# Attention steps of two heads and one key tile, with denominators in 32-column tiles of TensorE

**Profile.** The page is one execution under the profiler, slowest core; times in us unless marked ns, Lnnn a source line. Parts: engine busy times, 40 slices in busy tenths (PEclk is TensorE's granted clock), DMA queues, the critical chain, the costliest instruction groups (busy, mean ns, idle before and its releaser), DMA issues.

```text
span 890.6 us, 14448 instructions; the slowest of 8 cores (881.8 to 890.6 us)
## 1 busy us (share of the span) xinstructions
PE 763.5 (86%) x4512; PEld 259.3 (29%) x4512; DVE 560.1 (63%) x998; ACT 616.9 (69%) x652; POOL 194.1 (22%) x232
## 2 busy tenths in 40 slices
PE   0931988999999999998757958999999999999855
PEld 0410433333333333332212312333333333333322
DVE  6276733466666666688783757676666667656374
ACT  1044874888888888888647656888888888888432
POOL 1120010101110101111463233233233233321031
PEclk9975999999999999999979888999999999999997
DMA  8999272525252413164556343333144333423113
GB/s 232 320 267 119 54 119 60 113 69 93 66 97 87 91 42 48 28 151 124 162 165 172 48 66 42 77 78 77 21 83 77 78 70 55 83 44 113 48 25 118
DMA packets 104459, 86.42 MB, mean 97 GB/s; under 512 B 80448, under 2 KB 90688, under 8 KB 104384
## 3 DMA queue, kind: packets, MB, share of 16 engines
q0 software_dynamic: 45104, 45.63, 25.5%
q1 hardware_dynamic: 59280, 39.87, 17.6%
HBM read 68.69 MB, written 8.39 MB: 87 GB/s over the span
## 4 chain that ended last, share of the span: by engine, by line
PE 69%; DVE 10%; DMA 8%; issue 6%; ACT 2%; POOL 1%; SPq 1%; DVEq 1%; ACTq 0%; POOLq 0%
PE PS L1079 23%; PE PS L1024 23%; PE PS L1015 13%; PE PS L950 3%; DMA x2T<-yr 3%; DMA wst<-wmod 3%; DMA wtf<-tern 2%; PE PS L963 2%; PE PS L973 1%; PE PS L1094 1%; PE PS L1164 1%; DVE rt L733 1%; DVE x2T L643 1%; DVE ot L732 1%; POOL wop L448 1%
## 5 line engine op out<-in xcount | busy, mean ns | idle before, releaser
L574 ACT ACTIVATE pr<-PS,negB 128x1024 bf16<-128x1024 f32 x512 | 537.9, 1111 | 148.6 <-PE PS L1016 132.8
L1024 PE MATMUL PS<-pr,vv 128*64 128x512 bf16 x1024 | 261.0, 388 | 7.4 <-DVE rt L733 7.4
L1026 PE MATMUL PS<-pr,onesb 128*64 128x512 bf16 x1024 | 261.1, 388 | 0.0
L1024 PEld LDWEIGHTS PS<-pr,vv 128*64 128x64 bf16 x1024 | 98.0, 110 | 158.5 <-issue 94.4
L1026 PEld LDWEIGHTS PS<-pr,onesb 128*64 128x64 bf16 x1024 | 98.0, 110 | 0.0
L732 DVE COPY ot<-PS 64x512 f32<-64x512 f32 x64 | 43.7, 683 | 70.4 <-PE PS L1026 70.1
L1015 PE MATMUL PS<-q_st,kA 64*128 64x512 bf16 x256 | 76.9, 380 | 3.6 <-ACT pr L574 3.2
L1015 PE MATMUL PS<-q_sw,kB 64*128 64x512 bf16 x256 | 78.3, 387 | 0.4 <-ACT pr L574 0.4
L1016 PE MATMUL PS<-q_st,kA 64*128 64x512 bf16 x256 | 78.4, 387 | 0.0
L1016 PE MATMUL PS<-q_sw,kB 64*128 64x512 bf16 x256 | 77.3, 381 | 0.0
L401 POOL TENSOR_TENSOR gsq<-gpr,halfc 128x1 f32<-128x1 f32 x32 | 18.6, 581 | 204.8 <-DVE gpr L705 204.5
(11 more groups left out here) (156 smaller groups left out, 957.6 us busy)
## 6 DMA issues: line engine op xcount, KB each, us to landing
wst<-wmod POOLq DMA_DIRECT2D x32, 512.0 KB, 4.7
wst<-wmod SPq DMA_DIRECT2D x16, 512.0 KB, 19.9
x<-x POOLq DMA_DIRECT2D x16, 512.0 KB, 5.3
out<-x SPq DMA_DIRECT2D x16, 512.0 KB, 2.9
wq<-wq POOLq DMA_DIRECT2D x24, 256.0 KB, 5.8
xt<-x SPq DMA_DIRECT2D x8, 512.0 KB, 12.0
xt<-x POOLq DMA_DIRECT2D x8, 512.0 KB, 10.1
q_sw<-q_st SPq DMA_DIRECT2D x64, 64.0 KB, 2.3
```

The source lines that it names most:

```text
L574: a.activation(pr[:, s % 7, :], bank2(2 * (s % 3)), AF.Exp, bias=negB[:, c:c + 1], scale=0.125).then_inc(s_exp, 1)
L1024: t.matmul(PS[0:64, 6, :], vv[:, j + 8 * h, 2 * p + hd, :], pr[:, s % 7, c], start=a, stop=z)
L1026: ins = t.matmul(PS[64:128, 6, :], onesb[:, 0:64], pr[:, s % 7, c], start=a, stop=z)
```

**Old kernel.**

| | us |
|---|---|
| measured, median of 3 runs | 893.47 (893.41 to 893.55) |
| the profiled execution | 892.2 |
| its span on the slowest core (all cores 881.8 to 890.6) | 890.6 |
| TensorE matmul busy | 763.5 (86%) |
| ScalarE busy | 616.9 (69%) |
| VectorE busy | 560.1 (63%) |
| GpSimd busy | 194.1 (22%) |

**Reference program.**

```python
mod = (_silu(L0_c) @ L0_wmod).reshape(L0_c.shape[0], 6, 1, -1)
sa, ca, ga, sb, cb, gb = (mod[:, 0], mod[:, 1], mod[:, 2], mod[:, 3], mod[:, 4], mod[:, 5])
h = _layernorm(x, axis=-1) * (1 + ca) + sa
# attention of h (its own layer norm first): q, k, v of 16 heads x 64
scores = jnp.einsum('bhqd,bhkd->bhqk', q * scale, k * scale)
weights = jax.nn.softmax(scores.astype(jnp.float32), axis=-1).astype(scores.dtype)
out = jnp.einsum('bhqk,bhkd->bhqd', weights, v)
x = x + ga * (out.transpose(0, 2, 1, 3).reshape(b, s, HEADS * DIM_HEAD) @ Wo)
h = _layernorm(x, axis=-1) * (1 + cb) + sb
x = x + gb * ternary_linear(h)      # rows scaled to +-127 and rounded, weights -1, 0, 1
```

**Change tried.** A step becomes both heads of the pair with one key tile: the two row tiles hold the two heads, as keys and queries come out of their projections, so nothing is moved (`kall` holds the keys of all tokens, and `move_q`, `move_k` and their buffers go). The value products of the two heads are two column tiles of 64, with different exponentials as moving operands. The denominators leave `pv`: once in eight steps `dn` makes them in four column tiles of 32 (two heads x even and odd steps) in bank 7, and VectorE transposes and adds them (`denominators`, `normalise`). Head outputs are taken out once in 16 steps instead of 8. The exponentials have 11 buffers instead of 7. Norm products are made once in two head-blocks, for two key blocks and one query block together, and the table of filling units, the loads and the tail are laid out anew (the last two are not shown).

```diff
+    NR = 11
     x2T = sb("x2T", [128, 4, FC, 512], BF16, 0)
     wtf = sb("wtf", [128, FC, D], BF16, 0)
-    kA = sb("kA", [128, NP, 1024], BF16, 32)
-    kB = sb("kB", [128, NP, 1024], BF16, 48)
+    kall = sb("kall", [128, NP, S], BF16, 32)
+    gt1 = sb("gt1", [128, 512], F32, 64)
+    gt2 = sb("gt2", [128, 512], F32, 66)
+    row5 = sb("row5", [128, 512], F32, 68)
+    sqb = sb("sqb", [128, 512], BF16, 74)
+    sqc = sb("sqc", [128, 512], BF16, 75)
...
+    prs = [sb(f"pr{i}", [128, 1024], BF16, 104 + 2 * i if i < 7 else (124, 128, 134, 72, 138)[i - 7])
+           for i in range(NR + 1)]
...
-    kst0 = sb("kst0", [128, 4, 512], BF16, 140)
...
+    def pr(s):
+
+        return prs[s % NR + (s % NR == 10 and s >= 208)]
...
-            def move_q(g):
-                sy.dma_start(q_sw[hi, g % 2, :], q_st[lo, g % 2, :]).then_inc(d_swq[g % 2], 16)
-                sy.dma_start(q_sw[lo, g % 2, :], q_st[hi, g % 2, :]).then_inc(d_swq[g % 2], 16)
...
-            def move_k(p, b, src, sm):
-
-                c = slice((b % 2) * 512, (b % 2 + 1) * 512)
-                if b < 2:
-                    sy.dma_start(kA[lo, p, c], src[lo, :]).then_inc(sm, 16)
-                    sy.dma_start(kB[lo, p, c], src[hi, :]).then_inc(sm, 16)
-                else:
-                    sy.dma_start(kB[hi, p, c], src[lo, :]).then_inc(sm, 16)
-                    sy.dma_start(kA[hi, p, c], src[hi, :]).then_inc(sm, 16)
...
+    for h in range(65):
+        for pos in (-1, 0, 1):
+            u = ("D", h - 1, 0) if pos < 0 else (FX, FY)[pos].get(h)
+            if u and u[1] >= 0:
+                IDX[(h, pos)] = len(PLACE)
+                PLACE[u] = (h, pos)
...
+    for h in range(2, 61, 2):
+        NGAP[h] = 8 + len(NGAP)
...
-                if s >= 7:
-                    a.wait_ge(s_pv, s - 6)
+                if s >= NR:
+                    a.wait_ge(s_pv, s - NR + 1)
+                    if (s - NR) % 8 == 0:
+                        a.wait_ge(s_fp, done("D", (s - NR) // 8))
                 c = s // 16 % 4
-                a.activation(pr[:, s % 7, :], bank2(2 * (s % 3)), AF.Exp,
+                a.activation(pr(s)[:, :], bank2(2 * (s % 3)), AF.Exp,
...
+                e = h // 2 + 1
+                qc = nq[:, e % 2:e % 2 + 1]
                 v.wait_ge(s_np, NGAP[h] + 1)
-                if len(units) == 2:
+                if h < 28:
                     v.reduce_max(nrm[:, :], PS[:, 6, :], AX.X).then_inc(s_nm, 1)
                     v.wait_ge(s_nm, NGAP[h] + 1)
-                    for src, col in zip((lo, hi), cols):
-                        v.tensor_copy(col[lo, :], nrm[src, :])
-                        v.tensor_copy(col[hi, :], nrm[src, :])
+                    v.tensor_copy(qc[lo, :], nrm[hi, :])
+                    v.tensor_copy(qc[hi, :], nrm[hi, :])
+                    if h % 4 == 2:
+                        key_max((h + 2) // 4)
+                    else:
+                        v.tensor_copy(ksv[lo, :], nrm[lo, :])
...
+                guard(e)
+
+            def head_out(n):
+
+                v.wait_ge(s_pv, 16 * n + 16)
+                v.tensor_copy(ot[:, :], PS[:, 6, :]).then_inc(s_o, 1)
+
+            def denominators(a):
+
+                v.wait_ge(s_fp, done("D", a))
+                v.transpose(rt[:, 0, :], PS[:, 7, :]).then_inc(s_fe, 1)
+                v.drain()
+                if a % 2 == 0:
+                    v.tensor_copy(dsum[:, :], rt[:, 0, 0:512:32])
+                else:
+                    v.tensor_tensor(dsum[:, :], dsum[:, :], rt[:, 0, 0:512:32], ALU.add)
 
             def normalise(n):
                 p, qb = seg(n)
-                v.wait_ge(s_o, 2 * n + 2)
-                v.reciprocal(ru[:, :], rt[:, n % 2, 0:512:32])
-                v.drain()
-                v.tensor_copy(rt[:, (n + 1) % 2, :].rearrange("p (b c) -> p b c", c=32),
+                v.drain()
+                for q in (0, 32, 64, 96):
+                    v.tensor_copy(dsw[q:q + 32, :], dsum[q ^ 32:(q ^ 32) + 32, :])
+                v.drain()
+                v.tensor_tensor(dsw[:, :], dsum[:, :], dsw[:, :], ALU.add)
+                v.drain()
+                v.reciprocal(ru[:, :], dsw[:, :])
+                v.drain()
+                v.tensor_copy(rt[:, 1, :].rearrange("p (b c) -> p b c", c=32),
                               ru[:, :].unsqueeze(2).broadcast_to([128, 16, 32]))
                 v.drain()
-                v.transpose(rt[:, n % 2, :], rt[:, (n + 1) % 2, :])
-                v.drain()
-                v.tensor_tensor(attn[qb][:, p, :], ot[:, n % 2, :], rt[:, n % 2, :], ALU.mult
+                v.transpose(rt[:, 0, :], rt[:, 1, :])
+                v.drain()
+                v.tensor_tensor(attn[qb][:, p, :], ot[:, :], rt[:, 0, :], ALU.mult
                                 ).then_inc(s_at, 1)
...
-                else:
-                    head_out(h - 1)
+                if h >= 2 and h % 2 == 0:
+                    head_out(h // 2 - 1)
+                if h >= 1:
+                    denominators(h - 1)
                 if h in NGAP:
                     norm_out(h)
                 evacuate(h, 0)
+                if 28 <= h < 32:
+                    ternary(2 * (h - 28))
                 if h >= 2 and h % 2 == 0:
                     normalise(h // 2 - 1)
-                for n in MODS.get(h, ())[:1]:
+                    evacuate(h, 1)
...
             def qk(s):
-                g, hd, j = s // 16, (s // 8) % 2, s % 8
-                p, n, b = seg(g)[0], g % 2, 2 * (s % 3)
+                g, j, b = s // 16, s % 16, 2 * (s % 3)
+                p, n = seg(g)[0], g % 2
                 e = slice(j * 128, (j + 1) * 128)
-                if s % 16 == 0:
-                    if g == 0:
-                        t.wait_ge(d_k0, 128)
-                    elif g < 16 and g % 2 == 0:
-                        t.wait_ge(d_kk, 128 * p)
-                    t.wait_ge(d_swq[n], 32 * (g // 2 + 1))
-                if hd == 0:
-                    ke, qe = kA[0:64, p, e], q_st[0:64, n, :]
-                    ko, qo = kB[64:128, p, e], q_sw[64:128, n, :]
-                else:
-                    ke, qe = kB[0:64, p, e], q_sw[0:64, n, :]
-                    ko, qo = kA[64:128, p, e], q_st[64:128, n, :]
-                t.matmul(PS[:, b, :], ke, qe, start=True, stop=True)
-                t.matmul(PS[:, b + 1, :], ko, qo, start=True, stop=True,
-                         tile_position=(64, 0)).then_inc(s_qk, 1)
+                if j == 0 and g > 1:
+                    t.wait_ge(s_fe, done("Q", g))
+                t.matmul(PS[:, b, :], kall[0:64, p, e], q_st[0:64, n, :], start=True, stop=True)
+                t.matmul(PS[:, b + 1, :], kall[64:128, p, e], q_st[64:128, n, :],
+                         start=True, stop=True, tile_position=(64, 0)).then_inc(s_qk, 1)
 
             def pv(s):
-                p, hd, j = seg(s // 16)[0], (s // 8) % 2, s % 8
-                for h in range(2):
-                    c = slice(512 * h, 512 * h + 512)
-                    a, z = (j == 0 and h == 0), (j == 7 and h == 1)
-                    t.matmul(PS[0:64, 6, :], vv[:, j + 8 * h, 2 * p + hd, :], pr[:, s % 7, c],
-                             start=a, stop=z)
-                    ins = t.matmul(PS[64:128, 6, :], onesb[:, 0:64], pr[:, s % 7, c],
-                                   start=a, stop=z)
-                ins.then_inc(s_pv, 1)
+                p, j = seg(s // 16)[0], s % 16
+                t.matmul(PS[0:64, 6, :], vv[:, j, 2 * p, :], pr(s)[:, 0:512],
+                         start=(j == 0), stop=(j == 15))
+                t.matmul(PS[64:128, 6, :], vv[:, j, 2 * p + 1, :], pr(s)[:, 512:1024],
+                         start=(j == 0), stop=(j == 15)).then_inc(s_pv, 1)
+
+            def dn(a):
+
+                t.wait_ge(s_fe, done("D", a) - 1)
+                for r in range(4):
+                    for q in range(4):
+                        c = slice(512 * (q // 2), 512 * (q // 2) + 512)
+                        ins = t.matmul(PS[32 * q:32 * q + 32, 7, :], onesb[:, 0:32],
+                                       pr(8 * a + 2 * r + q % 2)[:, c],
+                                       start=(r == 0), stop=(r == 3))
+                ins.then_inc(s_fp, 1)
 
...
-                t.wait_ge(s_o, h)
+                t.wait_ge(s_o, h // 2)
                 t.wait_ge(s_sqr, SQN[h])
...
+                if h < 28:
+                    t.matmul(PS[0:32, 6, :], onesb[:, 0:32], sqx[:, :], start=True, stop=True)
+                    t.matmul(PS[32:64, 6, :], onesb[:, 0:32], sqb[:, :], start=True, stop=True)
+                    ins = t.matmul(PS[64:128, 6, :], onesb[:, 0:64], sqc[:, :],
                                    start=True, stop=True)
...
                         pv(8 * h - 1)
-                    fill(h, 0, range(0, 3))
+                        dn(h - 1)
                 elif b == 1:
-                    fill(h, 0, range(3, 5))
                     norm(h)
-                    fill(h, 0, range(5, 8))
```

(196 more changed lines are left out.)

147 lines of the change are left out of this document (52 added, 95 removed).

**Outcome.** New time over old: 1.0329, so slower.

| | before | after |
|---|---|---|
| median, us | 893.51 (893.41 to 893.60) | 923.50 (920.20 to 924.39) |
| ratio to before | 1 | 1.0329, 95% interval 1.0304 to 1.0354 |
| span of the profiled execution, slowest core, us | 890.6 | 921.8 |
| TensorE matmul busy on core 0, us (span of core 0) | 763.5 (890.6) | 726.9 (917.4) |
| VectorE busy on core 0, us | 560.1 | 597.7 |

The change made the kernel 3.3% slower. TensorE is busy 37 us less on core 0 and still ends 27 us later, so it idles 63 us more. The chain of waits that ended last is now 45% TensorE and 26% VectorE, against 69% and 10% before.

The account below looks back on a forecast made before the run. TensorE was taken to bound the main loop. Terms of -55, -5, +7, +8 and -3 us made -48 us, and with some head-output waits gone, about 843 us, 8 times in 10 between 822 and 872.

Parts of the forecast that it names:

- Four narrow tiles overlap: In the denominator products, four narrow column tiles run at once, so a group of 16 takes 4 x 0.215 = 0.86 us.
- TensorE's work in the loop falls by 53 us: Main loop: overlapping products save 55 us, fewer norm products 5 us; one more shape change a head-block costs 7 us.
- The shared bank leaves 0.1 to 0.2 us unhidden in each of 64 head-blocks (eight steps), 8 us in all.: In bank 7, the 0.72 us transpose of denominators before the next filling stays mostly hidden, costing some 8 us.
- Some waits for head outputs would go: Some waits for head outputs go; no separate size given, counted between the sum of -48 us and about 843 us.
- The strongest way to the other side: Narrow denominator products run at the pace of pairs or weight loads, 1.7 us a group: about 903 us; slower 0.07.
- 3 us would be gained at the start: At the start, removing the moves of queries and keys, which were not ending waits, gives 3 us.

**Why the prediction was wrong.**

The prediction was 843 us, faster; the kernel took 923.5 us against 893.5, 3.3% slower. Its sum priced TensorE's products well and VectorE badly: it took one hand-over to VectorE as nearly hidden and left VectorE's new operations out.

The main cause is that the change laid VectorE's in-order work onto TensorE's path, in two ways. The denominators share one PSUM bank (7) with the filling units, the projections that TensorE does between the attention steps, so a filling can't start until VectorE has transposed the denominators; and VectorE was given new small operations that add 38 us to its busy time and make it late at just that hand-over. Four kernels show the sizes; in the right column the denominator products write into the bank of the value sums, and all but the change itself serve for timing alone, as they don't make the block's denominators:

| | denominators in the filling bank | filling bank free of them |
|---|---|---|
| new small VectorE operations kept | 923.5 us (the change) | 882.4 us |
| new small VectorE operations left out | 884.7 us | 858.5 us |

With both edits, the filling bank freed and the small operations left out, the kernel took 858.5 us, 4% less than before the change. What TensorE does in the main loop, on one core of each:

| | loop, us | busy | idle | granted clock |
|---|---|---|---|---|
| before | 682 | 642 | 40 | 0.98 |
| the change | 706 | 600 | 106 | 0.95 |
| the change with both edits | 642 | 581 | 61 | 0.98 |

So of the 64 us that both edits take out of the loop, 45 us are waits of TensorE, and 19 us are the same products at a higher clock.

Point by point:

- *Four narrow tiles overlap.* Right: 16 products of 32 columns took 0.98 us to the next product, at 2.4 GHz, against 0.97 us by the sum with its change of shape. The Trainium skill (TensorEngine Tiling (Array Packing), Key Properties) says that a change of tiling mode drains TensorE; the trace agrees, with 0.32 us instead of 0.21 us for the first product after a change.
- *TensorE's work in the loop falls by 53 us* (products, norms and changes of shape together). Right in mechanism: with both edits, where the clock is as before, TensorE was busy 581.4 us in the loop against 642.0 us, 61 us less (over the whole execution 708.0 us against 763.5 us, 55.5 us less).
- *The shared bank leaves 0.1 to 0.2 us unhidden in each of 64 head-blocks (eight steps), 8 us in all.* This step failed. It took the transpose for one that starts at once. VectorE works in program order and often had evacuations, modulation sums and layer norm work ahead of it: fillings waited 52.7 us for the transpose on core 0, the denominator products over 20 us more for the bank, and in one place TensorE stood for 3.69 us because VectorE was 3.2 us late with a gate and a sum. With the denominators out of that bank and all work kept, the kernel took 41 us less, where the sum had 8 us.
- *VectorE's new operations.* They were missing from the sum. Four partition-shifted copies and an addition in each of 32 normalisations and the folding of the key maxima hold VectorE for some 50 us, 38.1 us of it the copies; with them left out its busy time fell by 38.4 us, as some other operations grew longer, and the kernel took 38.8 us less. With the shared bank each microsecond of VectorE's busy time thus cost about a whole one; short pauses between these operations are not counted in it. Added to the kernel before, the same operations gave 30.9 us of busy time and 18.0 us of run time, 0.58 us each; with the bank freed, taking them out gave 23.9 us for 36.9, 0.65 each. So VectorE was about half on the path already, and the shared bank put nearly all of it there. (TensorE waited 36 us for VectorE in the loop before the change; the prediction took the loop for nearly all TensorE.)
- *Some waits for head outputs would go, and, unsaid, TensorE would run at the clock of before.* In the change they went (31 us before, under 3 us after), but other waits for VectorE took their place, 80 us in all against 36 us; with both edits TensorE waited 30 us for head outputs again. The clock was also lower behind long waits: after the 3.69 us wait seven products of 512 columns took 3.10 us at a granted clock of 0.51, the 1.2 GHz level, where seven at 2.4 GHz took 1.67 us. From 300 to 450 us, where gates and modulation sums fall together, the mean clock is 0.90, against 0.99 before and 0.99 with both edits, as these lines of the stretch view show (the clock is the third number from the end; kernel before, change, both edits):

```profile
300.00:450.00 150.00, 140.07 (x900) 46.34 (x898) 106.87 (x190) 121.45 (x116) 29.23 (x41) 0.99 0.41 98
```

```profile
300.00:450.00 150.00, 121.51 (x775) 37.44 (x784) 104.58 (x209) 105.59 (x101) 31.71 (x41) 0.90 0.28 69
```

```profile
300.00:450.00 150.00, 135.47 (x961) 41.55 (x958) 110.96 (x179) 129.76 (x124) 43.82 (x50) 0.99 0.39 95
```

- *The strongest way to the other side* (slower than before) was put as narrow products that don't overlap, about 903 us. The time did end on the other side, but not by that way.
- *3 us would be gained at the start.* Missed: in the median of the eight cores the main loop's first exponential came at 147.5 us before, at 149.4 us in the change and at 151.6 us with both edits. No run shows why.

What stays open: with both edits the kernel is still 15 us above the forecast. Some 7 us of it are the start, 4 us later in the median where 3 us were to be gained. In the loop TensorE idled 61 us against 40 us before: 30 us for head outputs, as before, 11 us for transposed activations (`qT`, one buffer now instead of two), 12 us for VectorE's emptying of the filling bank and 8 us for ScalarE. The waits for `qT` fall in the last eight of 64 head-blocks, which took 88 us, against 77 us before; no run put the second buffer back, so that this causes it is argued, not shown. Nor does a run show whether the waits for head outputs come from the order of products that was used to free the bank. That ScalarE's wait for the denominator products, which comes with its ring of 11 buffers, costs nothing is shown: with it taken away, the kernel took 923.5 us.

The Trainium skill (TensorEngine Tiling (Array Packing), section PSUM Bottleneck) says that tiling speeds up TensorE but not the emptying of PSUM, which may then be the bottleneck. The runs agree, but it was not the time of the emptying that grew (64 transposes out of PSUM were busy 45.6 us, against 46.0 us before): TensorE's work fell by 61 us, and the lateness of VectorE at one bank, with the small operations that it got beside it, took more than that back.

**What to carry to other kernels.**

Before work is moved to free the busiest engine, list who must empty each PSUM bank, and read from the timeline what stands in that engine's program order ahead of the hand-over; the price is the lateness, not the 0.7 us of the operation. Count the small operations of the side engine too: here, with two engines in step through one bank, each microsecond of VectorE's busy time cost about one of the kernel, and about 0.6 without that bank. A wait of TensorE is paid twice if the clock falls behind it, as after the wait of 3.69 us, which cost 1.4 us more.

**What was not expected of the hardware.**

Tiny copies of VectorE can wait for GpSimd. Four copies of 32x16 elements take 0.70 us as a rule (0.17 us each); here, in the changed kernel, VectorE and GpSimd together:

```profile
467.75 5.67 DVE L739 COPY dsw<-dsum 32x16 f32<-32x16 f32 x4
...
468.18 4.67 POOL L426 TENSOR_TENSOR wop<-wos,row 128x1024 bf16<-128x1024 f32 x2
...
473.50 0.17 DVE L741 TENSOR_TENSOR dsw<-dsum,dsw 128x16 f32<-128x16 f32 x1
```

The four copies lasted from 467.75 to 473.42 us, while GpSimd made two multiplications of 128x1024 until 472.85. The longest of the 128 copies, the first of these four, took 5.13 us and ended at 472.89 us, just behind the second multiplication. In all the copies were busy 38.1 us, 0.30 us each, so at the usual 0.17 us each some 16 us of it were such waiting, an estimate. With these copies left out, other copies grew longer: the 32 copies `rt<-ru` of 128x512 were busy 21.6 us instead of 16.0 us. The Trainium skill (SBUF — State Buffer, Who interferes with whom) says that a VectorE copy in a two-port mode and a GpSimd instruction exclude each other from a shared pair of ports for a whole instruction; the trace agrees with that here, with a copy kept out through two multiplications in a row. That these copies ran in such a mode no run here shows.
